# A macaron block (half FFN, chunked gated attention, half FFN) on 8 cores: first stage reordered, some x loads moved to GpSimd's queue, three orders of small work changed

### What does this kernel compute?

```python
x = x + 0.5 * FFN(layernorm(x))
x = x + ATT(layernorm(x))
x = x + 0.5 * FFN(layernorm(x))

def FFN(x):                       # x = [real | imag], 512 features each
    W_real, W_imag = unfold(G1_R, G2_R), unfold(G1_I, G2_I)
    return concat(x_r @ W_real.T - x_i @ W_imag.T + b_r, x_r @ W_imag.T + x_i @ W_real.T + b_i)

def ATT(x):                       # 16 heads of 64, chunks of 64 tokens
    q, k, v = split(x @ W_qkv)
    local = softmax(causal(q @ k.T * 64**-0.5)) @ v          # inside a chunk
    cum_k, cum_v = exclusive cumulative sums over chunks of mean(k), mean(v)
    cross = sigmoid(q . cum_k * 64**-0.5)
    return (local + 0.5 * cross * cum_v) @ W_out
```

### What was edited?

Six things change, of which the diff shows the core. In the first stage the layer norms of tiles 0 to 3 all come before the second ones, GpSimd takes over those of tiles 0 to 2 in both, the weight loads stand later in GpSimd's order, and the order of transposes (T, L) and FFN pieces (F) on TensorE is another. The matmuls of q and k for head pairs 0 and 1 of block 0 run over token halves, the first half before the last two transposes. The loads of x tiles 8 to 13 go to GpSimd's queue, behind those of `wo`. The halves' sums of SIDE tiles stand one head pair later in GpSimd's order. PV takes two of its four parts at once, their gate matmuls (contraction over 32 rows) in turns; the gates' matmuls go over the four column groups in turn. In the last FFN tiles GpSimd's sum of halves stands ahead of the next tile's bias.

```diff
-NORMS = [("n1", 0), ("n1", 1), ("n1", 2), ("n2", 0), ("n1", 3), ("n2", 1), ("n2", 2), ("n2", 3)]
+NORMS = [("n1", t) for t in range(NS)] + [("n2", t) for t in range(NS)]
...
-PRO = [("T", 0), ("F", 0), ("T", 1), ("F", 1), ("T", 2), ("L", 0), ("F", 2), ("T", 3), ("L", 1),
-       ("F", 3), ("L", 2), ("L", 3)]
+PRO = [("T", 0), ("T", 1), ("F", 0), ("T", 2), ("F", 1), ("T", 3), ("F", 2), ("L", 0), ("F", 3),
+       ("L", 1), ("Q", 0), ("L", 2), ("L", 3)]
...
 def by_act(which, t):
-    return (which == "n1" and t < NS) or (which == "n3" and t >= 12)
+    return (which in ("n1", "n2") and t == 3) or (which == "n3" and t >= 12)
...
-                for f in range(8):
+                for f in (0, 2, 4, 6, 1, 3, 5, 7):
...
             def pv(b, j):
-                ps = (PVt, SS)[j % 2]
                 if j == 0:
                     te.wait_ge(s_ms, b + 1)
                     te.wait_ge(s_bd, b + 1)
-                elif j == 1:
                     te.wait_ge(s_exp, 8 * b + 8)
                 else:
-                    te.wait_ge(s_aev, 4 * b + j - 1)
+                    te.wait_ge(s_aev, 4 * b + 2)
...
                 for fp in range(2):
                     for par in range(2):
+                        for jj in (j, j + 1):
+                            r = slice(32 * jj, 32 * jj + 32)
...
+                            te.matmul((PVt, SS)[jj % 2][:, o:o + 256],
+                                      bd[r, fp * 128:fp * 128 + 128], tok[:, par],
+                                      start=fp == 0, stop=False, skip_group_check=True)
...
+            def qk_half(which, f, h):
+                d = (which, 0, f)
+                if h == 0:
+                    empty_bank(d)
+                    te.wait_ge(s_wl[0], 16)
+                c = slice(h * 256, h * 256 + 256)
+                for i in range(8):
+                    mm = te.matmul(bank(d)[:, c], wqk[:, "qk".index(which), i, f * 128:f * 128 + 128],
+                                   ln2t[:, i, c], start=i == 0, stop=i == 7, skip_group_check=True)
+                if h == 1:
+                    mm.then_inc(s_piece, 1)
...
             for what, t in PRO:
+                if what == "Q":
+                    te.wait_ge(s_le, 2)
+                    for f in range(2):
+                        qk_half("q", f, 0)
+                        qk_half("k", f, 0)
+                    continue
...
-                q_piece(b, 0)
-                k_piece(b, 0)
+                if b == 0:
+                    qk_half("q", 0, 1)
+                    qk_half("k", 0, 1)
+                    qk_half("q", 1, 1)
+                    scores(0, 0)
+                    qk_half("k", 1, 1)
+                else:
+                    q_piece(b, 0)
+                    k_piece(b, 0)
...
         # GpSimd
-            g.wait_ge(s_xl[1], 16)
-            load_qk(0)
+            shift_scale("n1", 0)
             g.wait_ge(s_bias, 16)
             g.tensor_scalar(bias_sb[:], bias_sb[:], 0.5, 1.0, MULT, MULT).then_inc(s_half, 1)
+            shift_scale("n1", 1)
+            load_qk(0)
...
             for i in range(2):
                 o = i * 512
                 g.dma_start(out=wo[:, :, o:o + 512], in_=w_out[:, :, o:o + 512]).then_inc(s_wo, 16)
+            for t in range(8, XSLOTS):
+                g.dma_start(out=xs(t), in_=x_in[t * 128:t * 128 + 128, :]).then_inc(s_xl[t], 16)
...
             for b in range(NB):
-                turning = []
                 for f in range(8):
                     if f >= 1:
                         scale_p(b, f - 1)
-                    for d in turning:
+                    for d in SIDE[b].get(f - 2, []):
                         halves(*d)
-                    turning = SIDE[b].get(f, [])
-                    for d in turning:
+                    for d in SIDE[b].get(f, []):
                         shift_scale(*d)
                         add_bias(*d)
...
                 for d in EARLY[b] + MID[b] + LATE[b]:
-                    if not by_act(*d):
-                        shift_scale(*d)
+                    if b == 3:
+                        for d0 in turning:
+                            halves(*d0)
+                        add_bias(*d)
+                        turning = [d]
+                        continue
+                    shift_scale(*d)
...
         # SyncE
-                    if b == 0 and f in (2, 4, 6):
-                        load(f + 6)
-                        load(f + 7)
```

More of the change, by code:

```diff
@@ L116 @@
 OUT_ST = [{0: 8, 1: 9, 2: 10}, {4: 12, 5: 13}, {}, {}]
-PRO = [("T", 0), ("F", 0), ("T", 1), ("F", 1), ("T", 2), ("L", 0), ("F", 2), ("T", 3), ("L", 1),
-       ("F", 3), ("L", 2), ("L", 3)]
-TURNS = [d for d in PRO if d[0] != "F"]
+PRO = [("T", 0), ("T", 1), ("F", 0), ("T", 2), ("F", 1), ("T", 3), ("F", 2), ("L", 0), ("F", 3),
+       ("L", 1), ("Q", 0), ("L", 2), ("L", 3)]
+TURNS = [d for d in PRO if d[0] in "TL"]
 TURN_AT = {d: k for k, d in enumerate(TURNS)}
 def by_act(which, t):
-    return (which == "n1" and t < NS) or (which == "n3" and t >= 12)
+    return (which in ("n1", "n2") and t == 3) or (which == "n3" and t >= 12)
 BY_POOL = [d for d in NORMS if not by_act(*d)]
 SCALED = {d: k + 1 for k, d in enumerate(BY_POOL)}
+DONE = {d: sum(e[0] == d[0] and by_act(*e) == by_act(*d) for e in NORMS[:k + 1])
+        for k, d in enumerate(NORMS)}
 def by_pe(which, t):
@@ L240, in turn_ps @@
         def turn_ps(what, t):
-            ps = (SS, PVt)[t % 2 if what == "T" else 1 - t % 2]
-            return ps[:, 0:512].bitcast(BF16).rearrange("p (f t) -> p f t", t=128)
+            o = 0 if what == "T" or t < 2 else 512
+            return (SS, PVt)[t % 2][:, o:o + 512].bitcast(BF16).rearrange("p (f t) -> p f t", t=128)
         def sums_ps(t):
@@ L270, in build_program @@
         s_n = {"n1": sem("s_n1"), "n2": sem("s_n2"), "n3": sem("s_n3")}
+        s_na = {"n1": sem("s_na1"), "n2": sem("s_na2"), "n3": sem("s_na3")}
         s_wd, s_le, s_sub, s_rc = sem("s_wd"), sem("s_le"), sem("s_sub"), sem("s_rc")
@@ L299, in build_program, with wait_norm @@
                 XP_AT["f1" if w0 == "n1" else "f2", t0] = len(XP_AT) + 1
+        def wait_norm(eng, which, t):
+            eng.wait_ge((s_na if by_act(which, t) else s_n)[which], DONE[which, t])
         def xs(t):
@@ L436, in pv @@
                     te.wait_ge(s_bd, b + 1)
-                elif j == 1:
                     te.wait_ge(s_exp, 8 * b + 8)
                 else:
-                    te.wait_ge(s_aev, 4 * b + j - 1)
-                te.wait_ge(s_pt[2 * j], 16 * (b + 1))
-                te.wait_ge(s_pt[2 * j + 1], 16 * (b + 1))
-                tok = msig[32 * j:32 * j + 32, :].rearrange("p (c par q) -> p par c q", par=2, q=64)
+                    te.wait_ge(s_aev, 4 * b + 2)
                 for fp in range(2):
@@ L445, in pv @@
                     for par in range(2):
[L446 to L460, removed]
@@ L461, in pv @@
-                mm.then_inc(s_pv, 1)
+                        for jj in (j, j + 1):
+                            r = slice(32 * jj, 32 * jj + 32)
+                            tok = msig[r].rearrange("p (c par q) -> p par c q", par=2, q=64)
+                            o = par * 512 + fp * 256
+                            te.matmul((PVt, SS)[jj % 2][:, o:o + 256],
+                                      bd[r, fp * 128:fp * 128 + 128], tok[:, par],
+                                      start=fp == 0, stop=False, skip_group_check=True)
@@ new lines, in pv @@
+                for jj in (j, j + 1):
+                    te.wait_ge(s_pt[2 * jj], 16 * (b + 1))
+                    te.wait_ge(s_pt[2 * jj + 1], 16 * (b + 1))
+                    for fp in range(2):
+                        f = 2 * jj + fp
+                        for c in range(8):
+                            par, i4 = c % 2, c // 2
+                            col = par * 512 + fp * 256 + i4 * 64
+                            for hp in range(2):
+                                d = f * 128 + hp * 64
+                                mm = te.matmul(
+                                    (PVt, SS)[jj % 2][hp * 64:hp * 64 + 64, col:col + 64],
+                                    v_sb[par * 64:par * 64 + 64, i4, d:d + 64],
+                                    PT[par * 64:par * 64 + 64, f, i4, hp * 64:hp * 64 + 64],
+                                    start=False, stop=True, skip_group_check=True)
+                    mm.then_inc(s_pv, 1)
@@ L486, in _ @@
                     continue
-                te.wait_ge(s_n["n1" if what == "T" else "n2"], t + 1)
+                wait_norm(te, "n1" if what == "T" else "n2", t)
                 if what == "T" and t < 2:
@@ L493, in _ @@
                     te.wait_ge(s_ts, t - 1)
-                    if t == 3:
-                        te.wait_ge(s_le, 1)
-                else:
-                    te.wait_ge(s_ts, t + 2 if t < 3 else 3)
-                    if t >= 2:
-                        te.wait_ge(s_le, t - 1)
+                else:
```

(69 more changed lines are left out.)

### Where does the old version spend its time?

One profiled execution on the slowest core, in us unless ns is written; L12 is line 12 of the kernel. 1 busy time (PEld: TensorE's weight loads), 2 busy tenths in 40 slices (PEclk: granted clock), 3 DMA queues, 4 the chain that ended last, 5 costly groups with the idle time before them and its releaser, 6 DMA issues.

```text
span 414.9 us, 8469 instructions; the slowest of 8 cores (410.2 to 414.9 us)
## 1 busy us (share of the span) xinstructions
PE 364.2 (88%) x2758; PEld 168.3 (41%) x2758; DVE 240.9 (58%) x428; ACT 193.8 (47%) x379; POOL 198.9 (48%) x150
## 2 busy tenths in 40 slices
PE   3675799918569989999999999999999999999984
PEld 3333344403124434444454444444544444445431
DVE  4756087503346866654767568447745455576355
ACT  3694154213228404665772026666750566643470
POOL 3755223018531882768435404785364345830183
PEclk9689699968869999999999999999999999999999
DMA  8999999974661530322275511222562302323156
GB/s 216 280 170 142 146 151 107 165 76 100 103 153 27 101 53 2 65 52 61 47 131 139 152 48 38 52 53 51 70 160 40 122 20 53 76 39 154 63 71 223
DMA packets 77147, 41.22 MB, mean 99 GB/s; under 512 B 60336, under 2 KB 72880, under 8 KB 77104
## 3 DMA queue, kind: packets, MB, share of 16 engines
q1 hardware_dynamic: 64544, 32.13, 34.8%
q0 software_dynamic: 12560, 8.56, 17.6%
HBM read 26.16 MB, written 8.39 MB: 83 GB/s over the span
## 4 chain that ended last, share of the span: by engine, by line
PE 69%; DMA 9%; POOL 5%; DVE 5%; ACT 4%; issue 4%; SPq 2%; DVEq 0%; ACTq 0%; POOLq 0%
PE D L333 17%; PE D L363 12%; PE D L371 11%; PE D L352 11%; PE D L382 9%; DMA lnf<-stage 8%; POOL x_sb L941 2%; PE SS L400 2%; DVE x_sb L755 1%; ACT junk L567 1%; POOL stage L936 1%; PE SS L446 1%; PE PVt L446 1%; SPq L1040 1%; POOL lnf L949 1%
## 5 line engine op out<-in xcount | busy, mean ns | idle before, releaser
L941 POOL TENSOR_TENSOR x_sb<-x_sb,bias_sb 128x1024 f32<-128x1024 f32 x32 | 75.2, 2350 | 28.2 <-ACT stage L603 24.4
L936 POOL TENSOR_SCALAR stage<-x_sb,negm,rstd 128x1024 bf16<-128x1024 f32 x40 | 47.7, 1193 | 70.7 <-ACT rstd L582 70.7
L363 PE MATMUL D<-ln2t,wqk 128*128 128x512 bf16 x256 | 63.8, 394 | 10.5 <-ACT v_sb L655 9.2
L956 POOL TENSOR_TENSOR P<-P,smr 128x512 bf16<-128x512 bf16 x32 | 33.3, 1042 | 69.5 <-DVE smr L833 65.8
L382 PE MATMUL D<-wv,ln2t 128*128 128x512 bf16 x256 | 61.7, 385 | 0.0
L371 PE MATMUL D<-ln2t,wqk 128*128 128x512 bf16 x256 | 60.9, 381 | 0.0
L352 PE MATMUL D<-wo,qT 128*128 128x512 bf16 x256 | 55.9, 379 | 2.1 <-DVE x_sb L755 2.1
L949 POOL TENSOR_TENSOR lnf<-lnf 128x512 bf16<-128x512 bf16 x28 | 32.1, 1153 | 33.0 <-DMA lnf<-stage 33.0
L661 ACT CAST qT<-D 128x512 bf16<-128x512 f32 x32 | 18.5, 578 | 60.0 <-PE D L363 59.6
L842 DVE TENSOR_REDUCE smx<-SS 128x8 f32<-128x512 f32 x32 | 22.1, 691 | 41.2 <-PE SS L400 40.9
L363 PEld LDWEIGHTS D<-ln2t,wqk 128*128 128x128 bf16 x256 | 25.4, 100 | 43.1 <-issue 15.0
(11 more groups left out here) (104 smaller groups left out, 446.5 us busy)
## 6 DMA issues: line engine op xcount, KB each, us to landing
x_sb<-x_in SPq DMA_DIRECT2D x16, 512.0 KB, 8.0
y_out<-x_sb SPq DMA_DIRECT2D x16, 512.0 KB, 3.0
wqk<-w_qk POOLq DMA_DIRECT2D x4, 1024.0 KB, 27.4
wv<-w_v POOLq DMA_DIRECT2D x2, 1024.0 KB, 24.9
wo<-w_out POOLq DMA_DIRECT2D x2, 1024.0 KB, 40.2
bias_sb<-bias_in SPq DMA_DIRECT2D x1, 512.0 KB, 7.9
PT<-P SPq DMA_TRANSPOSE x32, 2.5
lnf<-stage SPq DMA_TRANSPOSE x28, 3.1
```

The lines of the kernel that those rows point to most:

```text
L363: mm = te.matmul(bank(d), wqk[:, 0, i, f * 128:f * 128 + 128], ln2t[:, i, :], start=i == 0, stop=i == 7)
L936: g.tensor_scalar(stage[:, k % 3, :], xs(t), negm[:, m:m + 1], rstd[:, m:m + 1], ADD, MULT).then_inc(s_n[which], 1)
L941: g.tensor_tensor(xs(t), xs(t), bias_sb[:], ADD).then_inc(s_b1 if which == "n1" else s_b3, 1)
L956: g.tensor_tensor(p3, p3, smr[:, u % 2].unsqueeze(2).broadcast_to((128, 8, 64)), MULT).then_inc(s_pn, 1)
```

### How fast was the old version?

| What | Before |
|---|---|
| Time, median of 3 runs (lowest to highest) | 416.39 us (415.38 to 416.64) |
| The profiled execution: own time, span of its slowest core (core 1) | 416.52 us, 414.9 us |
| Spans of the 8 cores | 410.2 to 414.9 us |
| TensorE matmul busy | 364.2 us (88%) |
| VectorE, ScalarE, GpSimd busy | 240.9, 193.8, 198.9 us |
| Chain that ended last, by engine | PE 69%, DMA 9%, POOL 5%, DVE 5%, ACT 4%, issue 4% |
| TensorE busy and granted clock, 0 to 40 us | 34.18 us of 40, clock 0.83 and 0.91 in the two halves |
| TensorE busy and granted clock, 70 to 115 us | 28.38 us of 45, clock 0.91 and 0.77 in its two parts |
| TensorE busy and granted clock, 210 to 310 us | 98.41 us of 100, clock 1.00 |
| Landing of a load, median from issue: wqk, wv, wo | 27.4, 24.9, 40.2 us |

### What was expected?

The prediction took TensorE to bound the kernel from about 120 us, with waits before that. Block 0's waits 16, first stage 5, PV and gates 5 make 26 us: 416.4 - 26 = 390.4, say 391 us, range 382 to 401.

### Faster or slower?

The kernel now needs 3.0% less time.

The changed kernel takes 403.55 us (403.03 to 404.23, 4 runs), the kernel before 416.51 us beside it. The ratio is 0.9698 with a 95% interval of 0.9672 to 0.9725: 13 us faster, and 12.6 us above the predicted 391. One of the four executions of the kernel before (435.4 us) ran in the chip's slower state, and the ratio uses the other three. The profiled execution took 404.23 us, its slowest core (core 3) 402.7 us.

What follows compares the result with a forecast made beforehand.

Steps and rivals of the forecast that it cites:

- The main step: Block 0's waits: x loads leave the transposes' queue and the halves' sum comes a head pair later; 16 us gained.
- 17.1 us of such waits: TensorE's waits in block 0, 9.2 and 7.9 us, laid to a late SIDE transpose; most expected to go.
- The move of the x loads: Block 0: takes the x loads out of the queue where a SIDE transpose landed after 25.59 us; part of the 16 us.
- The other half of the step: Block 0, GpSimd: the halves' sum a head pair later gives some 5.7 us of slack; part of the 16 us.
- The first stage: Last n2 tile costs TensorE 4.4 us of waiting; q and k of two head pairs fill such gaps; 5 us gained.
- The 4 us left standing for the weight loads: Block 0: weight loads fill the DMA engines until about 85 us, so 4 us of the wait stays.
- PV, put at 4 us: Four gate matmuls take 0.54 us, sixteen times; two row groups side by side save half, 4 us.
- the gates, put at 1 us: The gates' column order on TensorE gives perhaps 1 us.
- The way named to the other side: GpSimd stands at x loads until about 85 us, first softmax scaling over 20 us late; about 420 us; slower 0.04.

### Why was the prediction wrong?

The direction was right and the size was half: 403.55 us instead of 391, outside the range that ended at 401.

**The main step failed: block 0's waits, put at 16 us of gain.** The prediction read a DMA transpose of 25.59 us right behind two x loads on the same queue, and took the queue for the cause. The cause is the load on the DMA engines that all queues share. With no x load left in that queue the same transpose took 25.0 us; with the x loads put back into it alone, 22.8 us. GpSimd's loads of weights, `wo` and x kept the DMA share at 1.05 to 1.24 between 40 and 100 us, and the six x loads, all issued by 40.2 us, had joined them. A softmax transpose took 24.2 us to land there, and TensorE still waited 11.5 us for a v eviction behind it; of the 17.1 us of such waits that the prediction counted, 5.6 us went. With only the x loads delayed to head pair 7, the wait fell to 1.9 us, the DMA share between 90 and 100 us fell from 1.05 to 0.43, and the last softmax transpose, now among the x loads, took 11.8 us instead.

The move of the x loads was worth 3.1 us the wrong way: with them put back among the transposes alone the kernel took 400.3 us. The other half of the step, the halves' sums a head pair later, held: with that alone put back the kernel took 409.1 us, so it gives 5.5 us. These two numbers need not add up to the worth of the step: the 7.9 us wait at the chunk sums stays away with either half put back, and both put back together were not measured. The first stage and this step together, put at 5 and 16 us, brought block 1 forward by some 5 us (154.7 to 148.6 us as a median over the cores, 0.9 us of it PV's). So the miss lies here.

The Trainium skill says this plainly in "DMA: Bandwidth & Descriptors", under "Issuing engines are not separate DMA queues": transfers that the scalar, sync or gpsimd engine starts run on the same 16 DMA engines and interleave. The traces here agree: a transpose waits as long for loads of another queue (25.0 us) as it had behind loads of its own (25.6 us).

**The 4 us left standing for the weight loads were too few.** The prediction named these loads, and the 85 us at which they end, but took the engines' fill as a small rest instead of as the limit. With the x loads delayed, the slowest transpose still took 19.4 us beside the weight loads alone.

**The first stage, put at 5 us, failed as well.** The kernel before leaves more room there than its table says: TensorE was busy 23.75 us of the first 40 (9.57 + 14.18), not the 34.18 given there. The first q and k pieces did start at 33.6 us instead of 45.4, and the 4.4 us wait at the last n2 tile is gone. But the masks' small load had moved from behind two large loads to behind four in GpSimd's order. It landed at 51.9 us, TensorE stood 13.9 us for it, and the third head pair began 2.4 us later than before (57.8 against 55.4 us, medians over the cores). With the masks loaded first that pair began at 45.1 us, 10.3 us earlier than before, and yet the kernel took 401.0 us, only 2.9 us less, since TensorE then only reached the crowded transposes sooner.

**PV, put at 4 us, gave 5.0; the gates, put at 1 us, gave nothing.** With both put back the kernel took 409.7 us. A pair of PV parts takes 1.24 us instead of 1.86, eight times. The gates' matmuls take 0.62 us in either column order; the 1.06 us that they took in block 0 before was a stretch at a granted clock of 0.50.

**One of the changes had no term in the sum.** In the last FFN tiles GpSimd's sum of halves now stands ahead of the next tile's bias. From block 3's output projection to the end the kernel before needs 31.9 us and the changed one 30.9 (medians over the cores). That this 1 us is that change's was not tested by a run of its own.

**The way named to the other side did not occur.** The prediction feared that GpSimd would stand at the x loads until `wo` had landed. GpSimd issued the six loads in 3.2 us, from 37.0 us on, without waiting for that.

So two causes of the measured 13 us are shown, each worth about 5 us by a run that took it back: the softmax scaling no longer waits behind the halves' sum, and PV's gate matmuls run two at a time. The x loads in GpSimd's queue cost about 3 us. Some 5.6 us of the gain (13 - 5.5 - 5.0 + 3.1) belong to none of these runs; about 1 us of that may be the last FFN tiles', and the rest stays open. It is not an earlier start of the head pairs, since the third began later. The main cause of what is missing is that block 0 still waits for DMA engines filled by bulk loads: TensorE stood 11.5 us at its last head pair, and 1.9 us with the x loads out of the way.

### What carries over to other kernels?

When a small transfer is slow, look at the share of all DMA engines in that stretch before blaming what stands ahead of it in its queue; moving a bulk load to another queue, issued earlier, can make it worse. A bulk load is out of the way only where no small transfer on the path runs beside it, so look at what runs at the place it moves to. A wait that stands in front of another hold is worth only what the later hold does not take back. Where two changes are meant to end the same wait, undoing each alone can show less than both are worth; undo them together too.

### What was not expected of the hardware?

In the changed kernel's block 0 a softmax transpose of 128x512 landed in 24.2 us at the most, with the DMA share at 1.05 and above, and in 2.4 us at the least, with the share at 0.27 and below (from 100 us on). Even issuing one took SyncE longer then: 9.85 us at 84.50, and 1.18 us at 97.90 when the loads were ending, in the changed kernel's rows of SyncE:

```profile
84.50 9.85 SPq L1077 DMA_TRANSPOSE PT<-P  x1
94.52 2.85 SPq L1070 DMA_TRANSPOSE lnf<-stage  x1
97.90 1.18 SPq L1077 DMA_TRANSPOSE PT<-P  x1
```

Matmuls of 32 rows in different row groups start in the same 0.01 us, and two of them take the time of one: PV's eight gate matmuls of a pair took 0.54 us to the first PV matmul (117.38 to 117.92), where four had taken 0.53 (124.15 to 124.68). The Trainium skill's "TensorEngine Tiling (Array Packing)", under "Key Properties", says that tiles can execute in parallel; the two row groups here agree.
